# Opening norms before the branches, late query rows in the Q stage, and held row loads, in an eight-core attention and gated low-rank block

## The edit

VectorE and ScalarE do the norms of blocks 0 to 3 before they branch to the code of their place (`row_stats`, `row_norm`, `row_rstd` and the first eight slots of `k_evictions`); the instructions are the same. SyncE holds its first stores until block 7 has landed, and the first chunk's store until the last piece of Wk has landed as well. In the K stage the loads of a chunk's four rows wait until all four transposes of the chunk before have landed, and the transposes of the next chunk are sent one K store earlier. The V bias is loaded before the second chunk is read back. Of the query rows only the first eight go through the V stage and `xq_scr`; later ones (places 0 to 2) are loaded into the free half of the second weight buffer (`xd_of`), normed in the Q stage, with the ScalarE part between two Q evictions, and transposed by the DMA right into the buffer that Q reads.

```diff
@@ class Place
+        self.nv_rows = min(8, self.nb)
         self.lnv = {}
-        for j in range(self.nb):
-            self.lnv.setdefault(j * (self.e - 8) // self.nb, []).append(j)
+        for j in range(self.nv_rows):
+            self.lnv.setdefault(j * (self.e - 8) // self.nv_rows, []).append(j)
@@ build_nc
+        def xd_of(j):
+            return W2[:, 16384 + j % 8 * D: 16384 + (j % 8 + 1) * D]
@@ prog_sync
-            xnt_store(0)
+            E.wait_ge(s_x4[3], 16)
             for m in range(8):
                 k_store(m)
                 if m == 1:
+                    E.wait_ge(s_wk[7], 16)
+                    xnt_store(0)
+                if m == 2:
                     xnt_store(1)
...
-                    if q == 1 and c + 1 < nch:
+                    if q == 0 and c + 1 < nch:
                         transposes(c + 1)
                         xnt_store(c + 1)
...
-            xt_load(1)
             for i in range(3):
                 E.wait_ge(s_kst[i], 16 * len(range(i, nk, 3)))
             E.dma_start(out=rf(BVB_AT, D), in_=bv_i).then_inc(s_bv, 16)
+            xt_load(1)
...
+            def xq_transposes(m):
+                E.wait_ge(s_qmm, KT * (m - 1))
+                for j in P.qchunks[m]:
+                    E.wait_ge(s_nrm, P.e + j + 1)
+                    E.dma_start_transpose(
+                        out=xt(m % 2, 4)[:, j % 4], in_=xd_of(j)).then_inc(s_txq[m % 2][j % 4], 16)
...
                 if m + 2 < nqc:
-                    xq_load(m + 2)
+                    xq_transposes(m + 2)
@@ prog_pool
-            nx = P.e + P.nb
+            nx = P.e + P.nv_rows
...
-                elif i >= 12:
-                    E.wait_ge(s_tx[i % 4], tx_count(i - 4))
+                elif i >= 12 and (i >= P.e or i % 4 == 0):
+                    for k in range(i - 4, i) if i < P.e else [i - 4]:
+                        E.wait_ge(s_tx[k % 4], tx_count(k))
...
+            if P.nb > 8:
+                E.wait_ge(s_vmm, P.nv)
+            for j in range(8, P.nb):
+                if j >= 16:
+                    m = (j - 8) // 4
+                    E.wait_ge(s_txq[m % 2][j % 4], 16 * (m // 2))
+                E.dma_start(out=xd_of(j), in_=xq[j * 128:(j + 1) * 128, :]).then_inc(s_xd[j % 8], 16)
@@ prog_vector (row_stats and row_norm are its ln_stats and ln_norm, with xd_of for late rows)
-            ln_stats(0)
-            for i in range(P.e):
-                if i < 7 and i != 3:
-                    ln_stats(i + 1)
-                ln_norm(i)
-                if i >= 7 or i == 3:
-                    ln_stats(i + 1)
+            row_stats(E, P, 4)
+            for i in range(4, P.e):
+                if i < 7:
+                    row_stats(E, P, i + 1)
+                row_norm(E, P, i)
+                if i >= 7:
+                    row_stats(E, P, i + 1)
...
+            if P.nb > 8:
+                row_stats(E, P, P.e + 8)
+                for j in range(8, P.nb):
+                    if j + 1 < P.nb:
+                        row_stats(E, P, P.e + j + 1)
+                    row_norm(E, P, P.e + j)
@@ block.vector, before by_place
+            row_stats(E, places[0], 0)
+            for i in range(4):
+                if i < 3:
+                    row_stats(E, places[0], i + 1)
+                row_norm(E, places[0], i)
             by_place(E, prog_vector)
@@ prog_scalar, the Q evictions
                 for c in range(KT):
+                    if c in (4, 7, 10, 13):
+                        j = 4 * (m + 2) + (c - 4) // 3
+                        if j < P.nb:
+                            row_rstd(E, P.e + j)
                     E.wait_ge(s_qmm, n + 1)
@@ block.scalar, before by_place (row_rstd is ln_act; k_evictions is the loop over P.slots)
+            E.wait_ge(s_mset, 2)
+            row_rstd(E, 0)
+            k_evictions(E, places[0], 0, 8)
             by_place(E, prog_scalar)
```

More of the change, by code:

```diff
@@ L293, in build_nc @@
         s_xqs = sem("xq_store")
+        s_xd = [sem(f"xq_load{i}") for i in range(8)]
+        s_txq = [[sem(f"xq_transposed{i}_{k}") for k in range(4)] for i in range(2)]
         s_aw_mm, s_aw_exp, s_aw_v = sem("aw_mm"), sem("aw_exp"), sem("aw_dve")
@@ L474, in xq_load @@
                 b = m % 2
[L475 to L479, removed]
+                E.wait_ge(s_vmm, P.vcount[nch - 2 + m, 3])
+                E.wait_ge(s_rmm, len([1 for rcn, _, _ in P.routes if rcn <= nch - 2 + m]))
                 if m == 0:
-                    E.wait_ge(s_xqs, 16 * P.nb)
+                    E.wait_ge(s_xqs, 16 * P.nv_rows)
                 E.dma_start(out=rb(XT_AT[b], len(blocks) * D).rearrange("p (b f) -> p b f", f=D),
@@ L799, in prog_tensor @@
                 nblk, b = len(blocks), m % 2
-                E.wait_ge(s_xl[b], 16 * (len([c for c in range(nch) if (nch + c) % 2 == b]) + m // 2 + 1))
+                if m < 2:
+                    E.wait_ge(s_xl[b], 16 * (len([c for c in range(nch) if (nch + c) % 2 == b]) + 1))
+                else:
+                    for k in range(nblk):
+                        E.wait_ge(s_txq[b][k], 16 * (m // 2))
                 x = xt(b, 4)
@@ L913, in _, with x_of, row_stats @@
             by_place(E, prog_tensor)
+        def x_of(P, i):
+            return xd_of(i - P.e) if i >= P.e + 8 else xs_of(i)
+        def row_stats(E, P, i):
+            b, j = i % 2, i - P.e
+            if j >= 8:
+                E.wait_ge(s_xd[j % 8], 16 * (j // 8))
+            elif 4 <= i < 8:
+                E.wait_ge(s_x4[i % 4], 16)
+            else:
+                E.wait_ge(s_x[i % 4], 16 * (i // 4) if i >= 8 else 16)
+            if i >= 2:
+                E.wait_ge(s_nrm, i - 1)
+            for k in range(4):
+                E.bn_stats(bst[:, b * 24 + k * 6: b * 24 + (k + 1) * 6],
+                           x_of(P, i)[:, k * 512:(k + 1) * 512]).then_inc(s_bn, 1)
+            E.wait_ge(s_bn, 4 * (i + 1))
+            E.bn_aggr(mv[:, 2 * b: 2 * b + 2], bst[:, b * 24:(b + 1) * 24]).then_inc(s_mv, 1)
@@ L916, in prog_vector, with row_norm @@
+        def row_norm(E, P, i):
+            b = i % 2
+            E.wait_ge(s_rstd, i + 1)
+            x = x_of(P, i)
+            E.tensor_scalar(x, x, mv[:, 2 * b:2 * b + 1], rsd[:, b:b + 1],
+                            op0=ALU.subtract, op1=ALU.mult).then_inc(s_nrm, 1)
         def prog_vector(E, P):
             nch = len(P.chunks)
[L918 to L941, removed]
-            ln_stats(0)
-            for i in range(P.e):
-                if i < 7 and i != 3:
-                    ln_stats(i + 1)
-                ln_norm(i)
-                if i >= 7 or i == 3:
-                    ln_stats(i + 1)
+            row_stats(E, P, 4)
@@ L1045, in prog_vector @@
                     for j in P.lnv.get(step, []):
-                        ln_stats(P.e + j + 1)
-                        ln_norm(P.e + j)
+                        if j + 1 < P.nv_rows:
+                            row_stats(E, P, P.e + j + 1)
+                        row_norm(E, P, P.e + j)
                     step += 1
@@ L1124, in _, with row_rstd, k_evictions @@
                          ).then_inc(s_mset, 1)
-            by_place(E, prog_vector)
[L1128 to L1140, removed]
+            row_stats(E, places[0], 0)
[3 more added lines that the diff above has]
+                row_norm(E, places[0], i)
+            by_place(E, prog_vector)
+        def row_rstd(E, i):
+            b = i % 2
+            E.wait_ge(s_mv, i + 1)
+            E.activation(out=lnv[:, b:b + 1], in_=mv[:, 2 * b + 1:2 * b + 2], func=AF.Ln,
+                         bias=cst[:, 1:2]).then_inc(s_ln, 1)
+            E.wait_ge(s_ln, i + 1)
+            E.activation(out=rsd[:, b:b + 1], in_=lnv[:, b:b + 1], func=AF.Exp, scale=-0.5
+                         ).then_inc(s_rstd, 1)
+        def k_evictions(E, P, lo, hi):
             acts = {4: [4], 5: [5], 6: [6], 7: [7]}
@@ L1146, in prog_scalar @@
                 acts.setdefault(first + 3 * (i % 4), []).append(i)
-            ln_act(0)
-            for s_, (kind, n, half) in enumerate(P.slots):
+            for s_, (kind, n, half) in enumerate(P.slots[:hi]):
+                if s_ < lo:
+                    continue
                 if kind == "T":
                     if n < 3 and half == 0:
-                        ln_act(n + 1)
+                        row_rstd(E, n + 1)
                     E.wait_ge(s_kmm, s_ + 1)
@@ L1160, in prog_scalar @@
                 for i in acts.get(n, []):
-                    ln_act(i)
+                    row_rstd(E, i)
                 m = n // 4
@@ L1169, in prog_scalar @@
                              bias=bks[:, kc:kc + 1]).then_inc(s_kev, 1)
+        def prog_scalar(E, P):
+            nch = len(P.chunks)
+            k_evictions(E, P, 8, len(P.slots))
             E.wait_ge(s_aw_mm, 1)
@@ L1182, in prog_scalar @@
                     for j in P.lnv.get(step, []):
-                        ln_act(P.e + j)
+                        row_rstd(E, P.e + j)
```

## What the kernel has to compute

```python
xn = layernorm(x)                      # x: (2, 8192, 2048), eps 1e-5, no scale or shift
# attention: 16 heads of 128, causal
q = (xn @ Wq + bq).reshape(b, h, t, dh)          # rows of x go straight to heads here
k = (xn @ Wk + bk).reshape(b, t, h, dh).transpose(0, 2, 3, 1)
v = (xn @ Wv + bv).reshape(b, t, h, dh).transpose(0, 2, 1, 3)
att = softmax(q @ k / sqrt(128) + causal_mask) @ v
att = att.transpose(0, 2, 1, 3).reshape(b, t, h * dh) @ Wo + bo
# feed-forward: 32 experts of rank 16, the top 2 taken
sc = xn @ Wr.T
g = softmax(sc) * top2_mask(sc);  g = g / (g.sum(-1) + 1e-8)
ffn = einsum(g, einsum(xn, U), V) * (0.9 + 0.2 * (g @ sigmoid(attr @ Wa[0])))[..., None]
return x + att + ffn
```

## Where the time went without the edit

| | before |
|---|---|
| time, median of 3 runs | 3014.32 us |
| profiled execution, its own time | 3012.93 us |
| its span on the slowest core (7) | 3011.4 us |
| spans of cores 0, 1, 2, 3 | 2871.6, 2978.1, 3005.0, 3004.5 us |
| spans of cores 4, 5, 6, 7 | 2866.1, 2978.0, 3000.1, 3011.4 us |
| TensorE busy on core 7 | 2953.4 us (98%) |
| VectorE, ScalarE busy on core 7 | 540.1 us (18%), 1126.1 us (37%) |
| DMA share on core 7, 25 to 50 us and 75 to 100 us | 1.00, 1.03 |
| granted clock on core 7, 25 to 50 us and 50 to 100 us | 1.00, 0.93 |
| last K store on core 7 at the end of the K stage, to landing | 16.22 us in the chain of waits |
| load of the V bias behind it | 7.66 us in the chain of waits |

### One profiled run, no edit

One profiled execution on the slowest core, in us unless ns is written; L12 is line 12 of the kernel. 1 busy time (PEld: TensorE's weight loads), 2 busy tenths in 40 slices (PEclk: granted clock), 3 DMA queues, 4 the chain that ended last, 5 costly groups with the idle time before them and its releaser, 6 DMA issues.

```text
span 3011.4 us, 51445 instructions; the slowest of 8 cores (2866.1 to 3011.4 us)
## 1 busy us (share of the span) xinstructions
PE 2953.4 (98%) x21884; PEld 1736.6 (58%) x21884; DVE 540.1 (18%) x1028; ACT 1126.1 (37%) x1098; POOL 84.8 (3%) x164
## 2 busy tenths in 40 slices
PE   5999999999999999999999999999999999999999
PEld 3444444444444444444444444488888888888844
DVE  3122222222111222222222221000000000000023
ACT  2222222222221000000000001399999999999900
POOL 1000000000000000000000000000000000000000
PEclk9999999999999999999999999999999999999999
DMA  9797887969974354332323222172242241131363
GB/s 172 149 197 159 164 172 161 175 157 160 176 146 129 100 147 113 86 104 71 94 96 84 92 68 103 76 221 80 90 143 79 80 139 66 66 125 66 68 151 111
DMA packets 287942, 363.99 MB, mean 121 GB/s; under 512 B 174545, under 2 KB 240274, under 8 KB 278738
## 3 DMA queue, kind: packets, MB, share of 16 engines
q1 hardware_dynamic: 260866, 204.14, 26.8%
q0 software_dynamic: 22080, 146.93, 21.6%
q10 hardware_dynamic: 4752, 9.44, 1.0%
HBM read 276.39 MB, written 121.96 MB: 132 GB/s over the span
## 4 chain that ended last, share of the span: by engine, by line
PE 91%; ACT 4%; DMA 3%; SPq 1%; issue 1%; DVE 1%; POOL 0%; another core or an unknown queue 0%; ACTq 0%; DVEq 0%; POOLq 0%
PE psa L774 29%; PE psa L735 21%; PE pso L881 13%; PE psa L857 12%; PE psa L901 4%; ACT rg L1215 4%; PE psa L808 4%; PE psf L735 3%; PE pso L735 3%; DMA w<-xb 2%; PE psa L905 1%; PE psf L841 1%; SPq L373 1%; DMA kt_scr<-rg 1%; DMA rg<-o_scr 0%
## 5 line engine op out<-in xcount | busy, mean ns | idle before, releaser
L1215 ACT ACTIVATE rg<-psa 128x1536 bf16<-128x1536 f32 x646 | 882.0, 1454 | 35.2 <-PE psa L857 31.6
L774 PE MATMUL psa<-w,rg 128*128 128x512 bf16 x4096 | 887.9, 380 | 5.0 <-DVE rg L1026 5.0
L735 PE MATMUL psa<-rg 128*128 128x512 bf16 x3104 | 680.4, 381 | 4.8 <-ACT rg L1153 4.3
L774 PEld LDWEIGHTS psa<-w,rg 128*128 128x128 bf16 x4096 | 401.1, 98 | 489.9 <-issue 9.3
L881 PE MATMUL pso<-rg 128*128 128x129 bf16 x7744 | 558.1, 221 | 3.3 <-DVE rg L1082 2.5
L857 PE MATMUL psa<-rg 128*128 128x128 bf16 (+2 forms) x4400 | 531.5, 260 | 4.7 <-issue 2.3
L735 PEld LDWEIGHTS psa<-rg 128*128 128x128 bf16 x3104 | 304.5, 98 | 374.5 <-issue 12.2
L881 PEld LDWEIGHTS pso<-rg 128*128 128x128 bf16 x7744 | 486.3, 98 | 46.2 <-issue 16.8
L857 PEld LDWEIGHTS psa<-rg 128*128 128x128 bf16 x4400 | 340.8, 98 | 59.7 <-issue 6.2
L1167 ACT ACTIVATE rg<-psa,bks 128x512 bf16<-128x512 f32 x194 | 133.1, 689 | 506.7 <-PE psa L735 471.2
L1026 DVE TENSOR_TENSOR rg<-psa,rg 128x512 bf16<-128x512 f32 x256 | 176.8, 693 | 762.6 <-PE psa L774 663.0
(11 more groups left out here) (88 smaller groups left out, 529.8 us busy)
## 6 DMA issues: line engine op xcount, KB each, us to landing
v_scr<-rg SPq DMA_DIRECT2D x64, 516.0 KB, 4.1
xnt_scr<-rg SPq DMA_DIRECT2D x16, 2048.0 KB, 14.2
kt_scr<-rg SPq DMA_DIRECT2D x64, 512.0 KB, 12.0
rg<-xnt_scr SPq DMA_DIRECT2D x16, 2048.0 KB, 10.0
rg<-v_scr POOLq DMA_DIRECT2D x15, 2064.0 KB, 13.7
rg<-xb POOLq DMA_DIRECT2D x60, 512.0 KB, 10.0
rg<-kt_scr POOLq DMA_DIRECT2D x15, 2048.0 KB, 8.8
rg<-wk POOLq DMA_DIRECT2D x8, 1024.0 KB, 56.3
```

Of the source, the lines that this page charges most:

```text
L735: mm = E.matmul(bank(s_ % 8, nblk * 128), w1_at(kt, kc), x[:, 0:nblk, kt, :], start=(kt == 0), stop=(kt == KT - 1))
L774: mm = E.matmul(bank(n % 6), x[:, k, kt, :], w2_at(kt, vc), start=(kt == 0), stop=(kt == KT - 1))
L1215: E.activation(out=rb(P.pt_at[t % 3], w), in_=psa[t % 2][:, 0:w], func=AF.Exp, bias=-C_SHIFT, scale=SCALE).then_inc(s_ex, 1)
```

## Measured

The kernel needs nearly the same time, 0.44% less.

| | before | with the change |
|---|---|---|
| time, median | 3014.40 us (20 runs) | 3005.64 us (20 runs) |
| ratio | | 0.9956, 95% interval 0.9937 to 0.9976 |
| span of the slowest core (7) | 3011.4 us | 3003.9 us |
| spans of cores 0, 1, 2, 3 | 2871.6, 2978.1, 3005.0, 3004.5 us | 2824.6, 2963.6, 2975.0, 3000.4 us |
| spans of cores 4, 5, 6, 7 | 2866.1, 2978.0, 3000.1, 3011.4 us | 2820.6, 2963.8, 2971.0, 3003.9 us |

The kernel is faster, by 0.44% (0.24 to 0.63%; that is 7 to 19 us of 3014.4). Cores 3 and 7 set the time in the trace after. They gained least, 4.1 and 7.5 us; cores 0, 2, 4 and 6 gained 29 to 47 us.

What follows compares the result with a forecast made beforehand. TensorE is busy for 98% of core 7's span, so only gaps around the changed places can be won back. Core 7 sets the end: 10 + 4 and perhaps 2 is 16 us of 3014, giving 2998 us, range 2989 to 3009.

Steps and rivals of the forecast that it cites:

- The first term: Start of the K stage on core 7: earlier norms kept by loads landing 8 to 10 us earlier; about 10 us.
- The other two: About 4 us at the entry to V, and perhaps 2 us from fewer pauses, on core 7.
- the opening's 9: Core 7's first statistics, ahead of the branch, start about 9 us earlier; 7 of it reach the first K tile.
- V entry: TensorE's 5.0 us wait for VectorE, which waits for the bias; its load no longer competes with columns; about 4 us.
- Fewer pauses: On core 7, which sets the end: perhaps 2 us, added last to the sum.
- the prediction's step: K stage, core 6: held loads and transposes sent one store earlier take most of the 9.0 us wait for DMA transposes.
- Late query rows: They change nothing on cores 3 and 7, with 8 blocks; on cores 2 and 6 they have two Q chunks of time.
- The feared stall of ScalarE between Q evictions: Q stage start, cores 2 and 6: ScalarE waiting for late rows stalls TensorE some 30 us, giving about 3022 us.

## Review

### Why the prediction was right in its range, and which of its steps were not

The forecast was 2998 us in a range of 2989 to 3009; measured were 3005.64 us, against 3014.40 before. The gain in medians is 8.8 us, and by the ratio of 0.9956 some 13 us (7 to 19); forecast were 16, as 10 + 4 + 2. The first term was right in its mechanism. The other two hardly showed, and two effects that the sum did not have came in, with opposite signs. So that the total lies in the range is in part luck.

- **The main cause: the held stores, which also let the early norms count.** SyncE's first stores wait until the rows of blocks 4 to 7 have landed, and VectorE and ScalarE norm blocks 0 to 3 before they branch. The K tile behind block 7's transposes starts at 70.7 and 70.5 us instead of 77.3 and 78.7 on cores 3 and 7: 6.6 and 8.2 us earlier. With everything but the held stores it started at 78.5 and 80.5 us, and the kernel took 3016.53 us against 3016.30 before (ratio 0.9992, interval 0.9976 to 1.0008). With the early norms as the only change it took 3015.07 us (ratio 0.9992, 0.9977 to 1.0007): the earlier start ended in a wait of 8.4 to 10.3 us for block 4's norm. With everything but the early norms it took 3009.78 us (0.9978, 0.9967 to 0.9989). So the held stores bring about half by themselves, and the early norms bring theirs only with them. The held stores were never run as the only change. The prediction said that the start is kept only if the loads land 8 to 10 us earlier, and sized the step at 10 us. The slowest load landed 6.8 and 10.1 us earlier (cores 3 and 7), and that of block 5, which block 4's norm stands behind, 4.9 and 8.6 us; the step brought 7.4 us on average.

- **Why not 7 us of the opening's 9, but 3.7 and 5.2, reached the first K tile.** VectorE's statistics did start 9 us earlier on core 7 (9.67 instead of 18.63 us). But TensorE still branches before its first transpose and starts it at 19.52 us, and the fourth norm then waits 3.37 us on ScalarE, which was held by TensorE. The Trainium skill, "Runtime: NRT & Kernel Launch", section "Instruction fetch mechanics", says that a taken branch to a target outside the fetched window must fetch it before execution goes on. The trace agrees as to the engines: VectorE on core 7 was late behind its branch (18.63 us, against 9.64 on core 0, whose branch comes first) and is on time ahead of it. No run here shows the fetch itself.

- **V entry: predicted 4 us, and about 1 was seen.** The step "its load no longer competes with 2 MB of columns" named the wrong competitor. The bias load waits for the last K store, and that store took 19.6 us on core 7 with the columns already behind it, because GpSimd sent two pieces of Wq at the same moment. With these held until the bias had landed, the store took 3.4 us and TensorE's wait, 7.2 us on core 7 and 4.4 on core 3 with the change, was gone. Over the eight readings with the bias ahead of the columns (cores 3 and 7 of four kernels) the wait was 4.7 us on average, over the six with the old order 5.8.

- **Fewer pauses: predicted 2 us "perhaps", and 0 to 1 was seen.** From the K tile behind block 7's transposes to the first V tile core 3 took 858.4 us before and 858.7 with the change, core 7 858.6 and 857.5.

- **Given back at the output product: not foreseen.** The wait for its first transposed rows was 10.0 and 7.6 us with the change on cores 7 and 3. In two traces of before it was 3.3 to 6.7 us. That is about 4 us on average, out of the 7.4 gained by the K stage's start. Its cause stays open: the wait was as long (12.4 and 9.2 us) with the early norms as the only change. The three terms seen in the traces, 7.4 + 1 - 4, make 4 us, and core 3's span fell by 4.1. Core 7's fell by 7.5, but only because its trace before had a granted clock of 0.98 from 2200 to 2450 us, where the others had 1.00: its attention stage took some 6 us longer.

- **Cores 2 and 6: they do show in the time, which the sum left out.** The prediction took the kernel before to end with core 7. In 12 of 37 recorded executions of before the slowest core was 2 or 6, and in none of 17 with the change. Over the executions before, the slowest core is on average 1 to 3 us later than the slower of cores 3 and 7, so about that much of the ratio's gain comes from here. As to the prediction's step: the waits for transposed chunks (16.8 and 9.0 us before) are gone, as forecast, but a second trace of before had only 3.0 and 4.2 us, so much of the first figure was that execution. With the row loads let out between the transposes again, waits of 3.3 and 4.0 us came back.

- **Late query rows: right for the slowest cores.** Places with 8 blocks have none. The feared stall of ScalarE between Q evictions did not come: on core 2 the first late row's statistics were used at 1616.80 us, right behind an eviction, and the evictions behind it follow each other every 3.45 us. On core 0, with 28 blocks, the V stage shrank from 481.2 to 447.9 us (494.5 to 975.7, and 478.2 to 926.1), which the time can't show. This part was not run by itself.

### What to carry to other kernels

An earlier start only counts up to the next shared resource. Follow it to the next load that it doesn't move, and clear that load's path in the same change: here stores that nobody waited for stood in the way of loads that TensorE waited for. Before naming what slows a transfer, list every queue's issues in that stretch. Judge a per-core wait by more than one execution before putting it into a sum. And count over many executions which core ends last: the one that does in the trace need not be the one that sets the time in the others.

### What the runs showed of the hardware that was not expected

- A 2 MB store from SyncE's queue, sent at 30 to 37 us into the loads that GpSimd's queue had had waiting since 5.9 us, and from 49 to 55 us on the first 512 KB K store behind it, cost these loads 4.5 to 13 us: the slowest of rows 4 to 7 takes 58.2 to 63.4 us with them, and 50.0 to 53.7 us without, on cores 3 and 7. The Trainium skill, "DMA: Bandwidth & Descriptors", section "Queues, rings and completion order", says that each DMA engine takes turns between the queues that have work, packet by packet. The rows agree: a queue's earlier issue gave its loads no precedence.
- It works the other way round too: a store of 512 KB took 19.6 us beside two pieces of Wq, and 3.4 us without them.
- A branch delays each engine separately: with the early norms, VectorE worked from 9.67 us and TensorE, behind its branch, from 19.52 us.
- A wait of TensorE can cost more than its length. With the change the V entry's waits of 4.4 and 7.2 us (cores 3 and 7) went with a granted clock of 0.93 and 0.86 from 950 to 975 us. Without them it was 1.00, and TensorE reached the first Q tile 6.2 and 8.9 us sooner after the first V tile.
